# Attention probabilities turned by VectorE in 32x32 blocks instead of by TensorE

### Which function is being tuned?

```python
# x: (32, 64, 256), ctx: (32, 1601, 256), all float32
def cross(x, ctx, wq, wk, wv, wo):              # x = layernorm(x)
    q, k_new, v_new = x @ wq.T, x @ wk.T, x @ wv.T
    k = concatenate([ctx, k_new], axis=1)       # 1601 + 64 keys of width 256
    v = concatenate([ctx, v_new], axis=1)
    attn = softmax(einsum('bqd,bkd->bqk', q, k) / 16)
    return einsum('bqk,bkd->bqd', attn, v) @ wo.T

def latent(x, W_q, W_dkv, W_uk, W_uv, W_o, b_o): # x = layernorm(x), 16 heads of 16
    q, c = heads(x @ W_q.T), x @ W_dkv.T         # c: 64 wide
    k, v = heads(c @ W_uk.T), heads(c @ W_uv.T)
    s = where(causal, -inf, einsum('bhqd,bhkd->bhqk', q, k))
    return merge(softmax(s / 4) @ v) @ W_o.T + b_o

x = x + cross(layernorm(x), ctx, ...)
x = x + latent(layernorm(x), ...)
x = x + ffn(layernorm(x), ...)                  # 256 -> 1024 -> 256, quantised, gated
```

### Which lines change?

The scores of the cross attention get another layout: one PSUM bank for each group of 32 queries, and in it four groups of keys on the partitions (4 x 32), with 417 columns each. The same matmuls then write 32 query rows at the partitions of each key group, and a 32x32 block of the result has one key group's 32 keys along the free axis, so that VectorE can turn the blocks in place (`dve.transpose`). Since one query's keys now lie in four partition groups, the maximum and the sum of a query are put together across partitions by small matmuls (`gather_max`, `add_sums`). The last context key stands in all four groups, and is taken out of the sum again. The latent attention is treated alike: scores by 32 keys, small matmuls for the maximum, VectorE turns two banks of 512 columns, and the value product is done the other way round (values as weights, probabilities moving), so that the output comes out turned, with the sums from a product with a block of ones. The transposes on TensorE of both probabilities and of the latent output go, and with them ScalarE's copies. The three normalisations and the other half of the spreading of keys go from VectorE to GpSimd. The context's keys are laid out by key groups in DRAM, two loads a batch instead of four. All engines get a new order of stages.

```diff
             def scores(p, b):
                 for d in range(DC):
-                    for i in range(4):
-                        mm = pe.matmul(PS[quarter(i), at:at + hi - lo], q_t[:, d, quarter(i)],
-                                       ctx_t_sb[p % 2][i // 2][:, d, lo:hi], start=(d == 0), stop=(d == DC - 1))
+                    for i in (2 * b, 2 * b + 1):
+                        for g in range(4):
+                            mm = pe.matmul(bank(i)[quarter(g), 0:SLOTS], q_t[:, d, quarter(i)],
+                                           ctx_t_sb[p % 2][b][:, g, d, :], start=(d == 0), stop=(d == DC - 1))
...
-            def turn_prob(dst, n):
-                for c in range(4 * n, min(4 * n + 4, CHUNKS)):
-                    mm = pe.transpose(dst[:, (c % 4) * P:(c % 4 + 1) * P], prob[:, c * P:(c + 1) * P], ident)
-                mm.then_inc(s[f"prob_t_mm{n}"], 1)
-            def turn_latent_prob(dst, n):
-                for h in range(4 * n, 4 * n + 4):
-                    mm = pe.transpose(dst[:, (h % 4) * P:(h % 4 + 1) * P], prob2[:, 2 * h:2 * h + 2, :], ident)
-                mm.then_inc(s[f"prob2_t_mm{n}"], 1)
...
+            def gather_max(p):
+                pe.wait_ge(s["max_made1"], due(p))
+                for g in range(4):
+                    for n in range(4):
+                        mm = pe.matmul(gathered_max()[quarter(n), 4 * g:4 * g + 4], minus_ident[:, quarter(g)], max1[:],
+                                       start=True, stop=True, skip_group_check=True)
+            def add_sums(p):
+                pe.wait_ge(s["exp_done"], due(p))
+                for i in range(4):
+                    mm = pe.matmul(gathered_sums()[quarter(i), :], fold, prob[:, i, 0:2], start=True, stop=True, skip_group_check=True)
+            def gather_latent_max(p):
+                for k in range(2):
+                    for b in range(2):
+                        for n in range(2):
+                            mm = pe.matmul(bank(5)[quarter(2 * b + n), k * 2 * HEADS:(k + 1) * 2 * HEADS], ident[:, quarter(2 * b + k)],
+                                           smax[:], start=True, stop=True, skip_group_check=True)
...
             def latent_values(p):
-                for h in range(HP):
-                    for b in range(2):
-                        for t in range(2):
-                            mm = pe.matmul(pv_banks(t)[half(b), h * HPW:(h + 1) * HPW], prob2_t[half(t), h, half(b)],
-                                           v_heads[p % 2][half(t), b, h, :], start=True, stop=True, skip_group_check=True)
+                for c in range(DC):
+                    for t in range(2):
+                        for b in range(2):
+                            for j in range(4):
+                                pe.matmul(pv_banks(b)[quarter(j), c * HALF:(c + 1) * HALF], v_heads[p % 2][half(b), at:at + QUARTER],
+                                          prob_h[half(b), j, :, c, t, :], start=(t == 0), stop=(t == 1), skip_group_check=True)
                 for t in range(2):
                     for b in range(2):
+                        for j in range(4):
+                            mm = pe.matmul(pv_banks(b)[quarter(j), P:2 * P], one_block[half(b), HD * (1 - t):HD * (1 - t) + QUARTER],
+                                           prob_h[half(b), j, :, :, t, :].rearrange("p n c q -> p c n q"),
+                                           start=(t == 0), stop=(t == 1), skip_group_check=True)
-            def turn_o2(p):
-                pe.wait_ge(s["o2_made"], due(p))
-                turn(bank(0), o2, "o2_t_mm")
...
+            def turn_blocks(lo, hi):
+                src = prob[:, :, 2:1 + SLOTS].rearrange("p i (c k) -> p i c k", k=QUARTER)[:, :, lo:hi, :]
+                return dve.transpose(prob_t[:, lo:hi].rearrange("p c i q -> p i c q"), src)
+            def turn_prob0(p):
+                turn_blocks(0, 8).then_inc(s["prob_t_made0"], 1)
+            def turn_prob1(p):
+                dve.wait_ge(s["exp_done"], due(p))
+                turn_blocks(8, 13).then_inc(s["prob_t_made1"], 1)
+            def turn_prob2_0(p):
+                dve.wait_ge(s["exp2_done0"], due(p))
+                dve.transpose(prob2_t[:, 0, :], prob2[:, 0, :]).then_inc(s["prob2_t_made0"], 1)
...
             def cross_exp(p):
-                act.activation(prob[:], PS[:, 0:KEYS], ACT.Exp, bias=minus_max[:], scale=1.0 / D ** 0.5,
-                               accum_out=sum1[:]).then_inc(s["exp_done"], 1)
+                for i in range(4):
+                    ins = act.activation(prob[:, i, 1:1 + SLOTS], bank(i)[:, 0:SLOTS], ACT.Exp, bias=minus_max[:, i:i + 1],
+                                         scale=1.0 / D ** 0.5, accum_out=prob[:, i, 0:1])
-            def copy_prob_t0(p):
-                act.copy(prob_t[:, 0:4, :], bank(6)).then_inc(s["prob_t_made0"], 1)
...
+            def norm(n, src, dst, name):
+                pool.tensor_scalar(dst[:], src[:], mean_var[n][:, 0:1], rstd[n][:], ALU.subtract, ALU.mult)\
+                    .then_inc(s[name], 1)
```

More of the change, by code:

```diff
@@ L71, in perceiver_kernel @@
         gscale_half = sb("gscale_half", [P, 1])
-        ctx_t_sb = [[sb(f"ctx_t_sb{h}{b}", [P, DC, KV]) for b in range(2)] for h in range(2)]
+        ctx_t_sb = [[sb(f"ctx_t_sb{h}{b}", [P, 4, DC, SLOTS]) for b in range(2)] for h in range(2)]
         rows_sb = [[sb(f"rows_sb{h}{b}", [P, 8, D]) for b in range(2)] for h in range(2)]
@@ L81, in perceiver_kernel @@
         xn1, xn2, xn3 = (sb(f"xn{n}", [P, D]) for n in (1, 2, 3))
[L82 to L85, removed]
+        xn1_t, q_t = sb("xn1_t", [P, DC, P]), sb("q_t", [P, DC, P])
+        prob = sb("prob", [P, 4, 1 + SLOTS])
+        prob_t = sb("prob_t", [P, CHUNKS, 4, QUARTER])
         o1, o1_t = sb("o1", [P, D]), sb("o1_t", [P, DC, P])
         x1 = sb("x1", [P, D])
-        x1b = [sb(f"x1b{n}", [P, D]) for n in range(3)]
+        x1b = [sb(f"x1b{n}", [P, D]) for n in range(2)]
         xn2_t, q2_t = sb("xn2_t", [P, DC, P]), sb("q2_t", [P, DC, P])
@@ L93, in perceiver_kernel @@
         k_heads = sb("k_heads", [P, DC, 2, GH, HALF])
[L94 to L99, removed]
+        v_heads = [sb(f"v_heads{n}", [P, 2 * (D + HD)]) for n in range(2)]
+        smax, smax_all = sb("smax", [P, 2, HEADS]), sb("smax_all", [P, 2, HEADS])
+        prob2 = sb("prob2", [P, 2, BANK])
+        prob2_t = sb("prob2_t", [P, 2, BANK])
+        o2_t = sb("o2_t", [P, DC, P])
         x2 = [sb(f"x2{n}", [P, D]) for n in range(2)]
@@ L112, in perceiver_kernel @@
                                           for name, w in (("stats", 6), ("mean_var", 2), ("var_eps", 1), ("rstd", 1)))
[L113 to L116, removed]
+        max1, minus_max = sb("max1", [P, 4]), sb("minus_max", [P, 4])
+        numbers = sb("numbers", [P, 14])
+        (den1, rsum1, plast, xmax, xs, rxs, cg, ch, ch127, hmax, hs, rhs_, qh, sd) = (
+            numbers[:, n:n + 1] for n in range(14))
         PS = ctx.enter_context(nc.psum_tensor("PS", [P, 8 * BANK], F32))
@@ L330, in _ @@
[L330 to L341, removed]
+            load_x_ln(0); load_consts(0); load_wqk(0); load_ctx0(0)
+            load_ctx1(0); load_wv(0); load_x_ln(1); load_rows0(0)
@@ L342, in _ @@
+            load_mixed(3); load_ctx0(4); load_ctx1(4); load_x_ln(5)
+            load_last(3); load_x_res(3); load_rows0(4); load_rows1(4)
+            load_rows2(4); load_mixed(4); load_ctx0(5); load_ctx1(5)
+            load_x_ln(6); load_last(4); load_x_res(4)
+            for p in range(5, 14):
                 load_rows0(p)
@@ L345, in _ @@
                 load_mixed(p)
[L346 to L352, removed]
+                load_ctx0(p + 1)
+                load_ctx1(p + 1)
+                load_x_ln(p + 2)
+                load_last(p)
+                load_x_res(p)
+                store(p - 5)
+            load_rows0(14); load_rows1(14); load_rows2(14); load_mixed(14)
+            load_ctx0(15); load_ctx1(15); load_last(14); load_x_res(14)
+            store(9); load_rows0(15); load_rows1(15); load_rows2(15)
+            load_mixed(15); load_last(15); load_x_res(15); store(10)
+            store(11); store(12); store(13); store(14)
+            store(15)
             for n in range(2):
@@ L406, in sum_values @@
                             rows_end_sb[b][:, c - 8, :] if n == 2 else rows_sb[p % 2][b][:, c, :]
-                        mm = pe.matmul(dst[quarter(i), 0:D], prob_t[:, c, quarter(i)], rows, start=start and c == chunks[0],
+                        mm = pe.matmul(dst[quarter(i), 0:D], prob_t[:, c, i, :], rows, start=start and c == chunks[0],
                                        stop=stop and c == chunks[-1], skip_group_check=True)
                 mm.then_inc(s[f"values_mm{n}"], 1)
-            def turn_latent_prob(dst, n):
-                for h in range(4 * n, 4 * n + 4):
-                    mm = pe.transpose(dst[:, (h % 4) * P:(h % 4 + 1) * P], prob2[:, 2 * h:2 * h + 2, :], ident)
-                mm.then_inc(s[f"prob2_t_mm{n}"], 1)
```

(222 more changed lines are left out.)

619 lines of the change are left out of this document (254 added, 365 removed).

### What did one profiled run look like?

The page is one execution under the profiler, slowest core; times in us unless marked ns, Lnnn a source line. Parts: engine busy times, 40 slices in busy tenths (PEclk is TensorE's granted clock), DMA queues, the critical chain, the costliest instruction groups (busy, mean ns, idle before and its releaser), DMA issues.

```text
span 482.0 us, 14090 instructions
## 1 busy us (share of the span) xinstructions
PE 440.2 (91%) x6068; PEld 290.4 (60%) x6068; DVE 284.5 (59%) x668; ACT 217.4 (45%) x426; POOL 93.5 (19%) x154
## 2 busy tenths in 40 slices
PE   1879499999999999999999999999999999999553
PEld 0454437576676758485757767584858576566232
DVE  1103163568675766665666757566656676587764
ACT  2142515463544446262736444463627364445432
POOL 0000150325030302112030303021120303031110
PEclk9989979999999999999999999999999999999887
DMA  8999949999687879696887869695969878500000
GB/s 260 380 347 339 372 122 389 360 332 328 210 280 237 287 256 319 198 356 227 294 286 239 276 233 286 252 314 202 362 217 303 281 244 266 198 15 1 13 11 22
DMA packets 62749, 119.46 MB, mean 248 GB/s; under 512 B 13792, under 2 KB 24672, under 8 KB 62304
## 3 DMA queue, kind: packets, MB, share of 16 engines
q1 hardware_dynamic: 62688, 118.58, 72.6%
HBM read 116.46 MB, written 2.10 MB: 246 GB/s over the span
## 4 chain that ended last, share of the span: by engine, by line
PE 81%; SPq 6%; DVE 4%; DMA 4%; ACT 2%; issue 1%; POOL 1%; DVEq 0%
PE PS L407 18%; PE PS L386 17%; PE PS L372 8%; PE PS L378 7%; PE PS L418 6%; PE PS L397 4%; PE PS L599 4%; SPq L196 3%; PE PS L413 3%; PE PS L574 3%; PE PS L366 3%; PE PS L656 3%; DMA w_raw<-in_w_up 2%; DMA ctx_t_sb<-in_ctx_t 2%; PE PS L534 1%; PE PS L648 1%
## 5 line engine op out<-in xcount | busy, mean ns | idle before, releaser
L386 PE MATMUL PS<-ctx_t_sb,qk_t 128*32 128x512 f32 (+1 forms) x1024 | 96.9, 508 | 2.0 <-ACT qk_t L1003 1.4
L1175 POOL TENSOR_TENSOR rstd<-var_eps,minus_half 128x1 f32<-128x1 f32 x48 | 28.0, 584 | 257.8 <-DVE var_eps L722 257.8
L1017 ACT ACTIVATE prob<-PS,minus_max 128x1665 f32<-128x1665 f32 x16 | 26.4, 1652 | 95.7 <-DVE minus_max L752 95.7
L747 DVE TENSOR_REDUCE max<-PS 128x1 f32<-128x1665 f32 x16 | 30.3, 1893 | 53.7 <-PE PS L386 53.7
L407 PE MATMUL PS<-rows_sb,prob_t 128*32 128x256 f32 x1024 | 61.2, 380 | 0.0
L386 PEld LDWEIGHTS PS<-ctx_t_sb,qk_t 128*32 128x32 f32 x1024 | 27.9, 110 | 51.1 <-issue 44.5
L407 PEld LDWEIGHTS PS<-rows_sb,prob_t 128*32 128x32 f32 x1024 | 33.1, 110 | 29.5 <-issue 10.3
L1071 ACT ACTIVATE prob<-prob 128x512 f32<-128x512 f32 x16 | 10.1, 630 | 55.8 <-DVE prob L799 55.8
L186 POOL TENSOR_TENSOR k_heads<-k_t,consts_sb 128x512 f32<-128x512 f32 x16 | 17.7, 1105 | 82.0 <-ACT k_t L1061 82.0
L407 PE MATMUL PS<-rows_end_sb,prob_t 128*32 128x256 f32 x512 | 30.5, 379 | 0.0
L397 PE MATMUL PS<-consts_sb,prob 128*128 128x128 f32 x208 | 28.6, 277 | 1.0 <-ACT prob L1017 1.0
(11 more groups left out here) (130 smaller groups left out, 892.2 us busy)
## 6 DMA issues: line engine op xcount, KB each, us to landing
ctx_t_sb<-in_ctx_t SPq DMA_DIRECT2D x96, 512.0 KB, 8.0
rows_sb<-in_ctx_rows SPq DMA_DIRECT2D x64, 512.0 KB, 6.0
rows_end_sb<-in_ctx_rows SPq DMA_DIRECT2D x32, 512.0 KB, 5.3
ctx_t_sb<-in_ctx_t SPq DMA_DIRECT2D x32, 65.0 KB, 7.6
x_ln<-in_x SPq DMA_DIRECT2D x16, 128.0 KB, 9.1
mixed_sb<-in_ctx_tail SPq DMA_DIRECT2D x32, 64.0 KB, 4.9
last_sb<-in_ctx_last SPq DMA_DIRECT2D x32, 64.0 KB, 7.5
x_res<-in_x SPq DMA_DIRECT2D x16, 128.0 KB, 7.6
```

What stands on the lines that cost most here:

```text
L386: mm = pe.matmul(PS[quarter(i), at:at + hi - lo], q_t[:, d, quarter(i)], ctx_t_sb[p % 2][i // 2][:, d, lo:hi], start=(d == 0), stop=(d == ...
L747: dve.tensor_reduce(max1[:], PS[:, 0:KEYS], AX.X, ALU.max).then_inc(s["max_made"], 1)
L1017: act.activation(prob[:], PS[:, 0:KEYS], ACT.Exp, bias=minus_max[:], scale=1.0 / D ** 0.5, accum_out=sum1[:]).then_inc(s["exp_done"], 1)
L1175: pool.tensor_tensor(rstd[n][:], var_eps[n][:], minus_half[:], ALU.pow).then_inc(s[f"rstd_made{n}"], 1)
```

### What were the times without the change?

| what | before |
|---|---|
| median of 3 runs (lowest to highest) | 483.73 us (483.71 to 485.06) |
| the profiled execution: its time / its span | 484.19 us / 482.0 us |
| TensorE busy, share of the span, instructions | 440.2 us, 91%, 6068 |
| VectorE busy | 284.5 us, 59% |
| ScalarE busy | 217.4 us, 45% |
| GpSimd busy | 93.5 us, 19% |
| DMA, mean rate over the span | 119.46 MB, 248 GB/s |
| chain that ended last: TensorE / DMA queue / VectorE / DMA | 81% / 6% / 4% / 4% |

### What happened to the run time?

The edit cost 3.4% of the run time.

The changed kernel takes 500.41 us (median of four runs, 498.87 to 501.67) against 483.72 us (482.93 to 485.06): 1.034 times as long, 95% interval 1.030 to 1.038. It is slower by 16.7 us.

What follows compares the result with a forecast made beforehand. The prediction took what TensorE issues for a pair to set the time. A net gain of about 1.1 us a pair, 17 us in all, less 2 us for waits and the longer drain, gave 468 us, range 455 to 482.

Steps and rivals of the forecast that it cites:

- the drain is one step longer: Between engines and at the end: stages passing back and forth with little slack, plus a longer drain, together take 2 us off the gain.
- the list of matmuls is shorter: TensorE, each pair: 23 turns removed give 2.5 us, added small matmuls cost 1.45; net gain about 1.1 us.
- 0.1 us for the latent keys and values: TensorE, each pair: latent keys and values may gain 0.1 us of time, counted among the added costs.
- short matmuls cost only 15 ns an instruction: TensorE, gatherings and sums: 56 instructions of a few columns at 15 ns each, about 0.85 us a pair.
- the way to the other side: TensorE waits for VectorE at maximum gathering and latent product, about 2 us a pair: about 498 us; slower given 0.13.
- Its turns: VectorE, each pair: 2690 more columns of turns, about 3 us at the rate of the maximum.
- The 20 us a pair that the prediction gave VectorE: VectorE, each pair: from 17.5 us, plus turns, minus three normalisations and a spreading, to about 20 of 25.5 us.

### Why was the prediction wrong?

The forecast was 468 us (455 to 482), faster; the kernel takes 500.4 us against 483.7.

**Main cause.** The new order of the programs puts one more step of latent attention and MLP behind the last scores, and the drain can't hide it. From the start of the latent scores in TensorE's step with the last cross scores to the end (the drain) it is 96.9 us instead of 77.65, 19.2 us more. The kernel before with these stages moved one step later, and only the buffers and waits fitted to that, took 498.0 us instead of 483.5, with a drain of 96.9 us too. Its fill, the stretch ahead of the middle, was 3.5 us shorter; the changed kernel's was 1.7 us longer, and the cause of that is open. The changed kernel with the step taken back was not run.

**The step that failed: "the drain is one step longer", which with all the waits between the engines was given 2 us.** It was seen and mis-sized: 19.2 us in the drain, and 14.5 us in all where it was the only change. A step more isn't a few waits more: each pair in flight still has all its latent attention and MLP to do, on engines that follow each other. In the drain TensorE starts the latent output of one pair after the other every 15 to 18 us (422.89, 440.38, 458.05, 473.38 us), and VectorE has 75.3 us of work there instead of 51.0. An estimate of that price could be read before: in the kernel before, the latent value products of its last two pairs start 16.1 us apart, and one more pair behind the last scores should cost about as much.

```profile
441.96 1.12 PE L599 MATMUL PS<-v_heads,prob_t 64*64 64x17 f32 x64
...
458.07 1.12 PE L599 MATMUL PS<-v_heads,prob_t 64*64 64x17 f32 x64 [0.24 <-ACT prob_t L1076]
```

**Right: the list of matmuls is shorter, by more than 1.1 us a pair.** From the start of a group to the start of the next, the turns that went away took 2.52 us a pair. Added were 0.43 us for the two gatherings of maxima, 0.18 for the sums, 0.45 for the latent value product and 0.08 for the latent scores; latent keys and values got 0.11 and the scores 0.03 us shorter. That is 1.5 us less, which makes 24.9 us of 26.44. (The prediction had 1.1: it counted 0.1 us for the latent keys and values as a cost, and they were a gain.)

**Wrong: that short matmuls cost only 15 ns an instruction.** At that price the prediction put the added matmuls of a few columns. Their own price is lower (32 instructions in 0.31 us), but the period, from one pair to the next in the middle, came to 25.91 us, not 24.9. TensorE stands still about once a step, for 0.3 to 2.5 us, mostly in or soon after a close sequence of short matmuls, and the profile shows nothing that it waits for: 9.3 us in eleven periods, 0.84 us each. The longest gap falls between two matmuls of one group, the latent sums, where the program has no wait:

```profile
239.54 0.63 PE L566 MATMUL PS<-prob_t,one_block 64*32 64x128 f32 x24
242.69 0.41 PE L566 MATMUL PS<-prob_t,one_block 64*32 64x128 f32 x5 [2.51 <-issue]
```

A packet of the instruction queue starts 2.4 to 2.8 us before TensorE goes on in all eleven gaps of the changed kernel, however long they are. For this one it passes at 240.13 us, here in the DMA view of 240.0 to 240.5 us (queue and kind, then packets, MB, share):

```profile
q8 instruction: 1, 0.02, 13.3%
```

And the gaps recur at a fixed count: in TensorE's own records of the trace (weight loads, matmuls and semaphores), neighbouring gaps are 257, 767, 1024, 1025, 767, 1025, 1024, 1023, 2049 and 1023 instructions apart, each within one of a multiple of 256.

The queue moved 1.00 MB in 61 packets, 16 KB each, for 7812 matmuls and as many weight loads, about 256 of them for a packet; it was 47 packets for 2 x 6068 before. The Trainium skill ("Runtime: NRT & Kernel Launch", section "Instruction fetch mechanics") says that an engine's instructions come in blocks of 16 KiB, 256 instructions, and that crossing a block's border is mostly hidden. The size of the packets and the 256 instructions agree with the trace; that it is hidden doesn't, where matmuls are short and the DMA engines full (97% busy in this gap). Two runs carry it beyond the profile: 48 matmuls of 4 columns a pair, added to the kernel before, cost 68 us in one burst and 18 us spread over four places; and the changed kernel without the 16 short matmuls for the latent sums, worth 0.5 us a pair, got 1.17 us a pair faster, while its gaps fell from 10.4 us in all to 2.4. That a late block of instructions makes the gaps fits all of this. No run held up that queue by itself, and why the blocks come late is open.

**Wrong: the way to the other side.** The prediction's strongest rival was that TensorE waits for VectorE at the gathering of the maximum and at the latent product, about 2 us a pair, which gives 498 us. The time was near by luck, not by its mechanism: in the eleven periods TensorE waits for VectorE once, 0.15 us. With VectorE's reciprocal of 1.76 us replaced by a copy of 0.42 us the period stayed at 26.06 us; only the drain got shorter, by 3.7 us, and the kernel took 496.3 us. VectorE at 77% of the middle was enough. Its turns were sized rightly (2690 columns estimated at 3 us; measured 1.23 + 0.85 + 0.69 + 0.68 = 3.4 us). The 20 us a pair that the prediction gave VectorE came true (77% of 25.91 us), but not from its terms: 17.5 + 3 - 3 x 0.42 and a spreading of 0.75 us less make 18.5 us, and the 1.76 us of the reciprocal was not among them.

**The sum.** Fill +1.7, eleven periods 11 x -0.53 = -5.9, drain +19.2: 15.0 us, of the 15.1 between the two profiled spans. Had the gaps not been, the middle would by estimate have given about 15 us (5.9 + 9.3), near what was forecast for the whole, and the drain would still have taken it back: without the latent sums the kernel ran 24.74 us a pair and took 484.6 us, the time of the kernel before.

### What carries over to other kernels?

Split a pipelined kernel's span by marks into fill, periods and drain before sizing a change of order: a gain per period times the number of periods stands against one whole pass of the stages that fall one step further behind, and with 16 pairs a pass of 16 to 19 us is worth more than 1 us a period. Where two dependent stages swap their places inside a step, every stage behind them moves by a step. And price short matmuls not by their length alone: count how many follow each other closely, and look for idle time marked issue, for which the profile shows no releaser.

### What did the runs show that was not expected?

- A burst of 48 matmuls of 4 columns (0.93 us a pair by their length) cost 4.2 us a pair: gaps of up to 4.4 us, and after a gap of 3.6 us a granted clock of 0.51 for 4.9 us. After a gap of 2.5 us in the changed kernel the clock stayed at 1.00, but after one of 1.16 us in the kernel with the burst it was 0.50 for 6.8 us: the length of the gap alone doesn't decide.
- TensorE's gaps without a releaser stand apart by a multiple of 256 of its instructions, to within one, and each ends 2.4 to 2.8 us after a packet of the instruction queue starts.
- VectorE's reciprocal took 1757 ns for 256 columns from PSUM, a copy of the same 424 ns; the block turn of 1024 float32 columns 1225 ns.
- GpSimd took 1246 ns for the normalisation of 256 columns that took VectorE 416 ns; off the path of the middle, it cost nothing there that the traces show.
